# Softmax of an attention stage split in two: a skewed order over heads, one Exp and a scaling instead of two Exps

**Trace summary.** One profiled execution on the slowest core, in us unless ns is written; L12 is line 12 of the kernel. 1 busy time (PEld: TensorE's weight loads), 2 busy tenths in 40 slices (PEclk: granted clock), 3 DMA queues, 4 the chain that ended last, 5 costly groups with the idle time before them and its releaser, 6 DMA issues.

```text
span 6431.6 us, 43129 instructions; the slowest of 8 cores (6396.4 to 6431.6 us)
## 1 busy us (share of the span) xinstructions
PE 3448.6 (54%) x15152; PEld 1613.6 (25%) x15152; DVE 1227.5 (19%) x1767; ACT 1699.8 (26%) x2525; POOL 0.2 (0%) x4
## 2 busy tenths in 40 slices
PE   3555666672233333333333333255878878878873
PEld 1222222231111111211221221122333323323332
DVE  1111000002222222122222122231112212202215
ACT  1222111104444444444444444111111121121111
POOL 0000000000000000000000000000000000000000
PEclk8676778895555555555555555577888889988886
DMA  3111333330000000000000000303343343343331
GB/s 100 53 53 49 79 98 104 109 98 5 2 0 2 0 2 0 2 0 0 2 0 0 0 0 0 118 33 98 111 118 95 102 129 93 93 137 94 94 101 52
DMA packets 347682, 358.73 MB, mean 56 GB/s; under 512 B 38736, under 2 KB 309200, under 8 KB 331088
## 3 DMA queue, kind: packets, MB, share of 16 engines
q1 hardware_dynamic: 320976, 228.04, 12.7%
q10 hardware_dynamic: 26496, 127.94, 6.1%
HBM read 347.44 MB, written 8.39 MB: 55 GB/s over the span
## 4 chain that ended last, share of the span: by engine, by line
PE 49%; ACT 23%; DVE 15%; issue 7%; DMA 5%; ACTq 1%; DVEq 0%; SPq 0%
PE psd L760 7%; PE psq L322 5%; PE pso L502 5%; DVE nm L440 5%; PE psg L725 5%; ACT ph L447 5%; PE psg L728 4%; ACT ph L454 4%; PE pst L474 4%; PE psu L738 3%; PE psu L735 3%; ACT scr L428 3%; DMA wqs<-wq 3%; PE pss L422 3%; ACT pt L491 3%
## 5 line engine op out<-in xcount | busy, mean ns | idle before, releaser
L474 PE MATMUL pst<-id,ph 128*128 128x128 f16 x2304 | 335.2, 310 | 1227.2 <-ACT ph L454 1227.2
L725 PE MATMUL psg<-yT,wgs 128*128 128x512 f16 x1024 | 469.8, 459 | 405.3 <-ACT wus L719 405.3
L474 PEld LDWEIGHTS pst<-id,ph 128*128 128x128 f16 x2304 | 250.0, 144 | 1295.9 <-issue 1295.9
L502 PE MATMUL pso<-pt,vsb 128*128 128x128 f16 x2304 | 337.2, 300 | 433.6 <-ACT pt L491 237.6
L322 PE MATMUL psq<-wqs,xqs 128*128 128x512 f32 x1024 | 494.6, 637 | 84.5 <-DMA xqs<-xqT 51.9
L428 ACT COPY scr<-pss 128x512 f32<-128x512 f32 x576 | 313.0, 587 | 614.9 <-PE pss L422 613.5
L760 PE MATMUL psd<-wd,gatedT 128*128 128x512 f16 x2048 | 456.6, 387 | 20.9 <-DVE wd L752 20.9
L728 PE MATMUL psg<-yT,wgs 128*128 128x512 f16 x1024 | 466.8, 456 | 0.0
L447 ACT ACTIVATE ph<-scr,nm 128x512 f16<-128x512 f32 (+7 forms) x128 | 283.4, 2214 | 448.5 <-DVE nm L440 448.5
L735 PE MATMUL psu<-yT,wus 128*128 128x512 f16 x1024 | 388.1, 379 | 0.0
L738 PE MATMUL psu<-yT,wus 128*128 128x512 f16 x1024 | 388.1, 379 | 0.0
(11 more groups left out here) (108 smaller groups left out, 2890.8 us busy)
## 6 DMA issues: line engine op xcount, KB each, us to landing
wqs<-wq SPq DMA_DIRECT2D x128, 512.0 KB, 3.7
wgs<-wgT SPq DMA_DIRECT2D x1024, 64.0 KB, 2.0
wds<-wdT ACTq DMA_DIRECT2D x64, 1024.0 KB, 4.9
wus<-wuT SPq DMA_DIRECT2D x1024, 64.0 KB, 2.0
xr<-x ACTq DMA_DIRECT2D x32, 1024.0 KB, 5.9
wos<-wo SPq DMA_DIRECT2D x16, 1024.0 KB, 6.3
xqs<-xqT ACTq DMA_DIRECT2D x64, 128.0 KB, 3.7
xts<-xq ACTq DMA_DIRECT2D x8, 1024.0 KB, 4.9
```

What stands on the lines that cost most here:

```text
L474: tr = TE.transpose(pst[pp][:, 128 * u:128 * (u + 1)], ph[rho][:, 512 * q4 + 128 * u: 512 * q4 + 128 * (u + 1)], id16[:])
L502: av = TE.matmul(pso[rho][:], vsb[:, ktile, 128 * g4:128 * (g4 + 1)], pt4[q4 % 2][:, 128 * u:128 * (u + 1)], start=(ktile == 0), stop=(kti ...
L725: mg = TE.matmul(psg[:, 0:512], wgs16[p][:, dc, :], yT[:, dc, 0:512], start=(dc == 0), stop=(dc == 15))
```

**Timings so far.**

- time before, median of 2 runs: 6683.5 us (6635.76 to 6731.23)
- time of the profiled execution: 6432.83 us
- its span in the trace: 6431.6 us
- TensorE busy (matmul): 3448.6 us (54%)
- ScalarE busy: 1699.8 us (26%)
- VectorE busy: 1227.5 us (19%)
- chain that ended last, by engine: TensorE 49%, ScalarE 23%, VectorE 15%, issue 7%, DMA 5%
- stretch 1800 to 4100 us, all in the attention stage: TensorE / VectorE / ScalarE busy: 807.6 / 493.2 / 964.8 us of 2300
- stretch 4200 to 6431 us, the stages behind it: TensorE busy, granted clock: 1615.8 us of 2231, 0.84

**Reference program.**

```python
q = rmsnorm((x @ Wq).reshape(b, s, 16, 128), q_gamma)
k = rmsnorm((x @ Wk).reshape(b, s, 4, 128), k_gamma)
v = (x @ Wv).reshape(b, s, 4, 128)
k, v = repeat(k, 4), repeat(v, 4)
scores = einsum('bqhd,bkhd->bhqk', q, k) * 128 ** -0.5
scores = where(causal, scores, min)
attn = softmax(scores, axis=-1)
out = einsum('bhqk,bkhd->bqhd', attn, v).reshape(b, s, 2048) @ Wo
x = layernorm(x + out + x)
ffn = (silu(x @ w_gate.T) * (x @ w_up.T)) @ w_down.T
x = layernorm(x + ffn)
```

**Patch.** Masking and maximum become `emit_sm_front`, which is emitted one step ahead of the Exp; the scores are emitted two steps ahead, behind the Exp. The second Exp, the Ln and the subtraction are gone: VectorE takes the reciprocal of the row sum and multiplies `ph` by it in place, float16 to float16. The transposes now wait for VectorE's product instead of ScalarE's second Exp.

```diff
-                def emit_softmax(i):
+                def emit_sm_front(i):
...
                     ve_scr_done[rho] = nm_done[rho]
                     dm_used[g % 2] = nm_done[rho]
+
+                def emit_sm_back(i):
...
                     wt(SE, ve, nm_done[rho])
+                    wt(SE, ve, li_done[rho])
                     wt(SE, te, te_ph_done[rho])
-                    sch(SE.activation(ph[rho][:, 0:512 * nb], scr[rho][:, 0:512 * nb],
-                                      ACT.Exp, bias=nm[rho][:], accum_out=ell[rho][:]))
-                    l_done = sch(SE.activation(lnl[rho][:], ell[rho][:], ACT.Ln))
-                    wt(VE, se, l_done)
-                    wt(VE, ve, nm_done[rho])
-                    n2 = ve.tick(VE.tensor_sub(nm2[rho][:], nm[rho][:], lnl[rho][:]))
-                    wt(SE, ve, n2)
-                    ex_done[rho] = se.tick(SE.activation(ph[rho][:, 0:512 * nb],
-                                                         scr[rho][:, 0:512 * nb],
-                                                         ACT.Exp, bias=nm2[rho][:]))
+                    exp_done = sch(SE.activation(ph[rho][:, 0:512 * nb],
+                                                 scr[rho][:, 0:512 * nb],
+                                                 ACT.Exp, bias=nm[rho][:],
+                                                 accum_out=ell[rho][:]))
+                    wt(VE, se, exp_done)
+                    li_done[rho] = vch(VE.reciprocal(li[rho][:], ell[rho][:]))
+                    ex_done[rho] = vch(VE.tensor_scalar(ph[rho][:, 0:512 * nb],
+                                                        ph[rho][:, 0:512 * nb],
+                                                        li[rho][:, 0:1], 0.0,
+                                                        op0=OP.mult, op1=OP.add))
...
-                    wt(TE, se, ex_done[rho])
+                    wt(TE, ve, ex_done[rho])
...
                 emit_stats(0)
+                emit_stats(1)
+                emit_sm_front(0)
                 for i in range(NIT):
...
                     if i + 1 < NIT:
-                        emit_stats(i + 1)
-                    emit_softmax(i)
+                        emit_sm_front(i + 1)
+                    emit_sm_back(i)
+                    if i + 2 < NIT:
+                        emit_stats(i + 2)
                     emit_tav(i)
```

More of the change, by code:

```diff
@@ L390, in build_program @@
                 ell = [e3(nc.sbuf_tensor(f"ell{i}", [128, 1], F32)) for i in range(2)]
-                lnl = [e3(nc.sbuf_tensor(f"lnl{i}", [128, 1], F32)) for i in range(2)]
-                nm2 = [e3(nc.sbuf_tensor(f"nm2{i}", [128, 1], F32)) for i in range(2)]
+                li = [e3(nc.sbuf_tensor(f"li{i}", [128, 1], F32)) for i in range(2)]
                 pss = [e3(nc.psum_tensor(f"pss{i}", [128, 512], F32)) for i in range(2)]
@@ L444, in emit_softmax @@
                     dm_used[g % 2] = nm_done[rho]
+                def emit_sm_back(i):
+                    g, h = it_gh(i)
+                    nb = g + 1
+                    rho = i % 2
                     wt(SE, ve, nm_done[rho])
+                    wt(SE, ve, li_done[rho])
                     wt(SE, te, te_ph_done[rho])
-                    sch(SE.activation(ph[rho][:, 0:512 * nb], scr[rho][:, 0:512 * nb],
-                                      ACT.Exp, bias=nm[rho][:], accum_out=ell[rho][:]))
-                    l_done = sch(SE.activation(lnl[rho][:], ell[rho][:], ACT.Ln))
-                    wt(VE, se, l_done)
-                    wt(VE, ve, nm_done[rho])
-                    n2 = ve.tick(VE.tensor_sub(nm2[rho][:], nm[rho][:], lnl[rho][:]))
-                    wt(SE, ve, n2)
-                    ex_done[rho] = se.tick(SE.activation(ph[rho][:, 0:512 * nb],
-                                                         scr[rho][:, 0:512 * nb],
-                                                         ACT.Exp, bias=nm2[rho][:]))
+                    exp_done = sch(SE.activation(ph[rho][:, 0:512 * nb],
[8 more added lines that the diff above has]
+                                                        op0=OP.mult, op1=OP.add))
                 def emit_tav(i):
@@ L520, in build_program @@
                 zev_eng = [0, 0]
+                li_done = [0, 0]
                 emit_stats(0)
+                emit_stats(1)
+                emit_sm_front(0)
                 for i in range(NIT):
```

**Effect.** The kernel now needs 14.7% less time.

The changed kernel takes 5554.2 us (median of 11 runs, 5474.5 to 5709.1) against 6533.4 us for the kernel before (median of 10, 6427.0 to 6731.2): the ratio is 0.8526, with a 95% interval of 0.8489 to 0.8562, so 14.7% less time. The profiled executions, 6431.6 us before and 5480.5 us after, differ by 951.1 us. Medians here include executions that the chip ran with a lower TensorE clock on one die or both; the ratios leave those out.

A forecast was written before the change was run, and what follows sets the result against it. The prediction took the latency of one serial chain, not an engine, to bound the attention stage. From 6683.5 us it subtracted 860 us for overlap and 100 us for the clock, giving about 5725 us, range 5500 to 5900.

The forecast's parts named there:

- The main cause: Attention stage: no engine is the limit but the latency of one serial chain, 18.3 us per step of 4 blocks.
- The path of a step: Attention, step of 4 blocks: about 5.2 us exposed ahead of 6.8 us of transposes and values, 12.0 instead of 18.3 us.
- the bound: Even attention steps: VectorE's scaling by the reciprocal costs at most 1.35 us, as a 2048-wide float32 to float16 scaling.
- The mean saving per step: Attention stage: 6.3 us less at 4 blocks, taken as 6.7 us on average, 128 times, 860 us.
- the half block on top: Attention stage: the mean step has 4.5 blocks and nearly all terms grow with blocks, so 6.7 instead of 6.3 us.
- The clock: Attention stage: TensorE, denser in work, may be granted more than 0.5, counted as 100 us.
- The starting point: Whole kernel before the change: 6683.5 us, from which the predicted savings were subtracted.
- The way to a slower kernel: Stages behind attention: clock falls from 0.84 to 0.5, matmul grows about 1100 us, time near 6850 us; slower had chance 0.01.

**Why the prediction was right in its total, and where two of its terms missed.**

**The main cause, right.** The prediction said that no engine limits the attention stage, but a serial chain of scores, maximum, two Exps and transposes, and that running these side by side brings the gain. The stage fell from 2634.1 to 1701.0 us, 933.1 of the 951.1 us between the profiled executions, while TensorE's busy time in it went only from 902 to 892 us. The order in which the parts are emitted is the largest share: with the new order alone and both Exps kept the stage took 2097.7 us, 536.4 us less. One Exp and the product alone, in the old order, gave 2413.7 us, 220.4 us less. Another 176.3 us came only from both together: in the new order the second Exp also holds up the score copies, which are ScalarE's too, so to remove it there is worth 396.7 us (2097.7 to 1701.0 us).

**The path of a step, right.** It was put at 12.0 us instead of 18.3 us for 4 blocks: in even steps mask, maximum and product exposed, in odd steps the Exp and the rest of the scores. The trace shows 11.7 us with these waits, and 11.8 us as the mean of the steps of 4 blocks. The product was put at up to 1.35 us, by a float32 to float16 scaling of the same width, and took 0.75 us; at 4 blocks it is paid in even steps alone, and without it the stage was 69.6 us shorter. The Trainium skill, page "VectorE: DVE Perf Modes", section "The perf-mode tier table", states 693 ns for a 2048-wide bf16 `tensor_copy` or `tensor_scalar` in SBUF and 1227 ns for one in float32. The traces agree in part: 754 ns for the float16 product, 1227 ns for the 2048-wide cast from float32 to float16 in another stage, but 1347 ns for the float32 to float16 scaling that gave the bound.

**The mean saving per step, too small.** From 6.3 us at 4 blocks the prediction went to 6.7 us for the mean step of 4.5 blocks and to 860 us for 128 steps. Measured: 933.1 us in 128 steps is 7.3 us a step. Two things were small. The spacing of the steps in the traces, taken by the one matmul of its own kind that closes the transposes of a step, fell at 4 blocks from 18.6 to 11.8 us, by 6.8 us and not 6.3, in part since the product was cheaper than its bound. And the half block on top was put at 0.4 us, where the saving grows from 2.8 us at 1 block to 11.7 us at 8, by 1.3 us a block and so 0.6 us for half a one. That term was 73 us short.

**The clock, wrong.** 100 us were counted for a granted clock above 0.5, because TensorE would be denser in work. It was denser, busy for 892 of 1701 us instead of 902 of 2634 us, and the clock stayed at 0.50; its matmuls were not shorter. The step that failed is the inference from the first stages, where clocks of 0.6 to 0.9 stand over busy shares of five to seven tenths. TensorE's busy row of the page before, and four matmuls out of a run of 32 in its first stage:

```profile
PE   3555666672233333333333333255878878878873
```

```profile
319.23 0.63 PE L221 MATMUL psk<-wkv,xTt 128*128 128x512 f16 x1
...
322.22 0.63 PE L223 MATMUL psv<-wkv,xTt 128*128 128x512 f16 x1
322.64 0.44 PE L221 MATMUL psk<-wkv,xTt 128*128 128x512 f16 x1
322.92 0.38 PE L223 MATMUL psv<-wkv,xTt 128*128 128x512 f16 x1
```

There the matmuls come in long runs, and the clock rises within a run: each takes 0.63 us at its start and 0.38 us further on (granted clock 0.50 from 318 to 322 us and 1.00 from 323 to 327 us). In attention much the same share consists of bursts of 4 to 8 matmuls of 128 columns, or of 2 of 512, with a wait behind most of them. With 1144 filler matmuls put into these waits the clock of the stage rose to 0.83, the same transposes went from 309 to 250 ns, and the stage took 1530.9 instead of 1701.0 us. So the gain exists, about 170 us, but this change does not reach it. The fillers changed two things at once, the waits between the bursts and the amount of work; which of them raised the clock these runs do not show. The Trainium skill, page "TensorE: Matmul & The Clock Gate", section "Part 1: The HAM clock gate", says that the array runs at half rate by default and that its recent activity releases the full one. The traces agree in this: 0.50 with the short bursts, 0.83 with the gaps filled, and the rest of the kernel unchanged.

**The starting point, high.** The sum went from 6683.5 us, a median of two; ten runs have a median of 6533.4 us. Predicted were 960 us less, measured 979 us between the medians and 951 us between the profiled executions. The absolute time came out 171 us below the 5725 us predicted, of which the starting point accounts for 150 us. Within the saving the two errors, 100 us too much for the clock and 73 us too little for the overlap, nearly cancelled, and 18 us fell away outside the attention stage, which the sum did not have: 960 - 100 + 73 + 18 is 951. That the total came so close was luck; that the gain came from the overlap was not.

**The way to a slower kernel did not come true.** The prediction's strongest way to the other side was that a shorter attention would cost the stages behind it their clock, with 1100 us on top of 5725 (which makes 6825, not the 6850 us given). They kept their clock of 0.84 and their length, 2289 us before and 2285 us after.

**What to carry to other kernels.**

Where the busy times of three engines add up to about the length of a stage, suspect that they take turns and look at the timeline of one step. If they do, try the order of emission first: here it was worth 536 us, and a whole Exp pass over the scores 220 us. Look for what stands behind a wait on the same in-order engine: an instruction that delays a second chain (here the Exp ahead of the score copies) is worth more once the rest overlaps, here 397 instead of 220 us. Count nothing for a higher TensorE clock from a higher mean busy share: where the matmuls still came in short bursts between waits, as here, the clock stayed as before.

**What the runs showed of the hardware that was not expected.**

More work on TensorE made the kernel faster. With 1144 unused 128x512 matmuls in the waits of the attention stage the granted clock went from 0.50 to 0.83, a 128x128 transpose from 309 to 250 ns, a 128x512 score matmul from 604 to 442 ns on average, and the stage from 1701.0 to 1530.9 us. The fillers were busy for 434.3 us, mostly where TensorE had waited before. On all eight cores the stage took 1514 to 1531 us, against 1701 us without fillers. This is one profiled execution, 5350.0 us in all against 5474.5 us for the fastest run of the changed kernel; a second one took 5484.9 us.
